# A graph network's gathers: GpSimd's loop of staged index columns against straight code that reads the full index table

## The diff under test

`gather_tiles` has no turns, no loop and no copies any more. All 416 pairs of a pass are written out, each with its constant wait values, and each gather takes its index column straight from the full table. The tile `stage` and the semaphore `staged` are gone. The order of the gathers, the ring, and what a pair waits for stay.

```diff
-def gather_tiles(nc, pool, idx, stage, staged, used, fetch):
-
-    def turn(i, half):
-        r = 2 * i + half
-        first = isinstance(r, int) and r == 0
-        nc.gpsimd.tensor_copy(stage[:, half, :], idx[:, bass.ds(2 * RING * r, 2 * RING)]).then_inc(staged, 1)
-        need_apart(pool, staged, r + 1)
-        for k in range(RING):
-            if not first:
-                for sem in used:
-                    need_apart(pool, sem, RING * (r - 1) + k + 1)
-            for j in range(2):
-                fetch(k, j, stage[:, half, 2 * k + j:2 * k + j + 1])
-
-    turn(0, 0)
-    turn(0, 1)
-    with pool.Fori(1, TURNS // 2) as i:
-        turn(i, 0)
-        turn(i, 1)
+def gather_tiles(nc, pool, idx, used, fetch):
+
+    for n in range(PAIRS):
+        for sem in used:
+            need_apart(pool, sem, n - RING + 1)
+        for j in range(2):
+            fetch(n % RING, j, idx[:, 2 * n + j:2 * n + j + 1])
...
-                gather_tiles(nc, pool, g.idx_x, stage, staged, (summed,), fetch)
+                gather_tiles(nc, pool, g.idx_x, (summed,), fetch)
...
-                gather_tiles(nc, pool, g.idx_kv, stage, staged, (weighed, weighed_too), fetch)
+                gather_tiles(nc, pool, g.idx_kv, (weighed, weighed_too), fetch)
```

More of the change, by code:

```diff
@@ L700, in gcn_edges @@
         rows = sb("gc_rows", [P, RING * 2 * D])
-        stage = sb("gc_stage", [P, 2, 2 * RING], I32)
         hot = sb("gc_hot", [P, RING, 2, P])
@@ L705, in gcn_edges @@
         place = sb("gc_place", [P, 2 * TILES])
-        staged, placed, hot_ready, summed, evacuated, cleared = (
-            sem("gc_staged"), sem("gc_placed"), sem("gc_hot_ready"), sem("gc_summed"), sem("gc_evacuated"),
+        placed, hot_ready, summed, evacuated, cleared = (
+            sem("gc_placed"), sem("gc_hot_ready"), sem("gc_summed"), sem("gc_evacuated"),
             sem("gc_cleared"))
@@ L1489, in attention_edges @@
         kv = sb("at_kv", [P, 2 * RING, SLOT])
-        stage = sb("at_stage", [P, 2, 2 * RING], I32)
         prod = sb("at_prod", [P, 2, GROUP * 2])
@@ L1514, in attention_edges @@
         hot_t_in = [sem(f"at_hot_t_in{b}") for b in range(2)]
-        staged = sem("at_staged")
         (t_cast, h_cast, stepped, multiplied, scored, weighed, weighed_too, evacuated, cleared) = (
```

## The program it belongs to

```python
h = x @ W                                            # layer 0: a GCN
msgs = h[src] * norm[:, None]
x = layernorm(x + segment_sum(msgs, dst))

for l in range(3):                                   # then three attention layers
    Q, K, V = typed transforms of x (4 node types)
    kt = typed transform of K[src] (3 edge types)
    scores = sum(Q[dst] * kt, -1) / scale * mu[edge_type]
    w = softmax of scores over the edges of one dst
    agg = segment_sum(V[src] * w, dst)
    x = layer_norm(x + agg @ Wo + bo)
    x = layer_norm(x + gelu(x @ w1 + b1) @ w2 + b2)
```

## Baseline

| | |
|---|---|
| median of 3 runs | 6563.27 us (6554.43 to 6564.42) |
| the profiled execution, first to last instruction (its span) | 6558.3 us |
| mean granted TensorE clock | 0.974 |
| PE, DVE, ACT, POOL busy, share of the span | 82%, 69%, 50%, 62% |
| mean busy share of the DMA engines in an attention pass | 0.80 |

### Its profile

The page is one execution under the profiler, slowest core; times in us unless marked ns, Lnnn a source line. Parts: engine busy times, 40 slices in busy tenths (PEclk is TensorE's granted clock), DMA queues, the critical chain, the costliest instruction groups (busy, mean ns, idle before and its releaser), DMA issues. The chain is left out here.

```text
span 6558.3 us, 128194 instructions
## 1 busy us (share of the span) xinstructions
PE 5376.9 (82%) x28010; PEld 4214.7 (64%) x28011; DVE 4522.3 (69%) x11029; ACT 3285.2 (50%) x10707; POOL 4047.3 (62%) x3930
## 2 busy tenths in 40 slices
PE   4566666697888888999888888889997888888897
PEld 3344444496666666788766666668896666666786
DVE  7433333356888888666488888876656888888697
ACT  0333333454666666323466666652244666666443
POOL 0677777546777777233577777743356777777343
PEclk9999999998999999999999999999998999999998
DMA  4444444578777777112887777741168777777111
GB/s 137 123 141 141 140 138 142 154 262 256 233 237 234 234 235 234 31 32 79 275 254 239 234 235 238 236 137 32 32 209 266 236 236 233 238 239 234 38 48 42
DMA packets 574994, 1165.93 MB, mean 178 GB/s; under 512 B 86616, under 2 KB 334128, under 8 KB 574752
## 3 DMA queue, kind: packets, MB, share of 16 engines
q0 software_dynamic: 239984, 774.78, 40.4%
q1 hardware_dynamic: 321359, 377.52, 17.5%
q10 hardware_dynamic: 13536, 12.33, 0.6%
HBM read 966.73 MB, written 204.00 MB: 179 GB/s over the span
## 5 line engine op out<-in xcount | busy, mean ns | idle before, releaser
L1621 POOL DMA_INDIRECT at_kv<-kv_table,at_stage x1664 | 1656.4, 995 | 545.0 <-issue 403.5
L1637 ACT COPY sums<-ps x2499 | 949.8, 380 | 1141.6 <-PE ps L1733 1116.8
L1718 PE MATMUL ps<-at_wv,at_hot 128*128 128x264 f32 x3328 | 1026.7, 403 | 348.5 <-ACT at_hot L1654 194.4
L1621 POOL DMA_INDIRECT at_kv_last<-kv_table,at_stage_last x832 | 824.7, 991 | 273.1 <-issue 205.4
L764 POOL DMA_INDIRECT gc_rows<-x_scaled,gc_stage x832 | 807.4, 970 | 269.9 <-issue 238.3
L1718 PEld LDWEIGHTS ps<-at_wv,at_hot 128*128 128x128 f32 x3328 | 515.1, 191 | 613.7 <-DVE at_wv L1820 354.4
L1733 PE MATMUL ps<-sums,at_hot_t 128*128 x3328 | 873.7, 386 | 26.7 <-DVE at_prod L1802 20.9
L825 PE MATMUL ps<-gc_rows,gc_hot 128*128 128x256 f32 x1664 | 552.4, 428 | 287.3 <-DMA gc_rows<-x_scaled,gc_stage 286.8
L1802 DVE TENSOR_TENSOR at_prod<-ps,at_kv 128x512 f32<-128x512 f32 x832 | 571.5, 687 | 285.5 <-DMA at_kv<-kv_table,at_stage 265.3
L1701 PE MATMUL ps<-zeros_b 128*128 128x264 bf16 x2508 | 695.8, 278 | 32.5 <-PEq L93 19.0
L1733 PEld LDWEIGHTS ps<-sums,at_hot_t 128*128 128x128 f32 x3328 | 579.2, 194 | 188.5 <-issue 19.9
(11 more groups left out here) (411 smaller groups left out, 10812.2 us busy)
## 6 DMA issues: line engine op xcount, KB each, us to landing
kv_table<-pj_v_next SPq DMA_DIRECT2D x98, 396.0 KB, 3.5
kv_table<-pj_k_next SPq DMA_DIRECT2D x98, 384.0 KB, 2.8
at_hot_t<-hot_columns SPq DMA_DIRECT2D x104, 256.0 KB, 4.2
at_kv<-kv_table,at_stage POOLq DMA_INDIRECT x1664, 3.8
at_hot<-hot_rows SPq DMA_DIRECT2D x104, 256.0 KB, 4.8
at_rec<-block_records SPq DMA_DIRECT2D x104, 226.0 KB, 4.1
kv_table<-pj_v SPq DMA_DIRECT2D x49, 396.0 KB, 3.2
kv_table<-pj_k SPq DMA_DIRECT2D x49, 384.0 KB, 2.6
```

Of the source, the lines that this page charges most:

```text
L1621: nc.gpsimd.indirect_dma_start(kv[:, 2 * k + j, :], None, g.tab_d.rearrange("t n c -> (t n) c"), bass.IndirectOffsetOnAxis(index, 0)).then ...
L1637: act.copy(dest, source).then_inc(evacuated, 1)
L1718: mm = t.matmul(own[j], hot[:, slot % HRING, j, :], wv[:, slot % WRING, j, :], start=False, stop=True, skip_group_check=True)
```

## Measured

The edit saved 1.0% of the run time.

| | before | after |
|---|---|---|
| median, us | 6563.85 (6554.43 to 6567.25, 4 runs) | 6495.85 (6492.89 to 6496.16, 4 runs) |
| the profiled execution: time, span | -, 6558.3 | 6496.16, 6494.4 |

The ratio is 0.990, with a 95% interval of 0.9886 to 0.9914: faster by 68 us. The forecast was 94 us (6469), with a range of 6452 to 6530. The sign and the range held; a good quarter of the gain is missing, and the question is where it went.

The account below looks back on a forecast made before the run. GpSimd's instruction stream was taken as the clock of all four passes. Savings of 2 x 24.4 + 24.3 + 20.5 = 93.6 us off the 6558.3 us span give 6464.7, plus 5.0 for the median: 6469 us, range 6452 to 6530.

Parts of the forecast that it names:

- The copies' price: Index copies in GpSimd's stream: removing them and their gaps saves 24.4 us in each of layers 0 and 1, 24.3 in the last.
- The code's length: GpSimd's code, now 832 written-out gathers a pass, must be fetched while running: 0 to 49 us a pass, taken as zero.
- rival 1: Slower: straight code is not fetched ahead all the way and GpSimd stops at ends of stretches, 6595 to 6667 us; chance 0.10.
- (b): Gathers read their index column from a table 832 wide instead of 64: 15 ns either way per gather, taken as 0.
- (a): Register arithmetic for wait values and the loop's compare and branch on GpSimd: taken as 0; 4 us a pass if it counted.
- rival 2: No change: few fetch stops or a slower read of the wide table eat most of the gain, 6550 to 6576 us; chance 0.04.
- Rival 3: GpSimd's wait on the ring replaces the copy, gathers starting only when VectorE frees the slot; about half left, 6516 us; chance 0.06.
- No second engine is within 24 us of the pace: After the change VectorE keeps 111 us of slack and TensorE 156 in an attention pass, so the gain reaches the end.
- Term (d): Gathers stretched to up to 1.44 us by something outside the copies: 32 us a pass, the same before and after.
- The GCN: GCN pass: 19.8 us from 25 heads of turns plus 0.7 us at the start, 20.5 us saved.

## Afterwards

### Why the prediction was right, and where it was off

**The copies' price: right.** 24.4 us a pass were worked out, and all that is no gather on GpSimd fell by 25.5 to 25.9, of which 1.3 is the gap without an owner. Gathers that are not stretched start 1.25 us apart through the whole pass, at every 32nd too. That the gain is the copies' is shown by the run with the copies kept (1.0002).

**The code's length, rival 1: out.** The page of the profile counts packets and megabytes of the instruction queue, first before and then after:

```profile
q14 instruction: 71, 0.57, 0.0%
```

```profile
q14 instruction: 110, 0.90, 0.0%
```

From 1660 to 2600 us, inside layer 0's pass, this queue has no packet before, and after it has 11, one every 84 us:

```profile
q14 instruction: 11, 0.09, 0.0%
```

So GpSimd's code came in beside the gathers, and no gap of microseconds stands in any pass. By the Trainium skill (Runtime: NRT & Kernel Launch, Instruction fetch mechanics) crossings between blocks of straight code are mostly hidden; the trace agrees. The prediction's estimate of 35 blocks from that page looks too high: by its block of 16 KiB the 0.33 MB more are, as an estimate, 20. The same page has a stall where a taken branch leaves the two blocks that are held. The prediction held that rule against the trace, but the loop of before is no case of it: its first branch back is at 1684 us, and no packet arrived from 1660 to 2600, so its code had stayed. No run here tests the stall.

**The wide table, (b), and register work, (a): right at 0.** The unstretched gather has 0.95 us still, and the gap 0.30. (There are 4 x 832 = 3328 gathers, not 3336; it changes nothing.)

**No change, rival 2: out.** Rival 3, the wait on the ring, is out by its own mark: one gap over 0.3 us a pass. Its core was nearer to the truth than 0.06 says: those behind could not follow far. But in the kernel after they did not stop GpSimd through the ring; with the gathers made shorter (one input) they did, for 74.8 us.

**"No second engine is within 24 us of the pace": this step failed.** VectorE's slack was read as the pass less its waits for gathers, 1109 - 138 = 971 us, and TensorE's as its idle time, 156 us. Neither is slack. A wait is put down to what came last; behind the 138 us for gathers lay waits for TensorE's transposes, which came next. The gathers moved up by 16 us in the pass of layer 0 altogether, and 104 us of those waits changed their name. TensorE's idle 156 us are in good part handovers with ScalarE and VectorE (92 and 77 us before, 117 and 47 after) that hardly shrink when gathers come sooner. Its real pace was measured, not computed: 1088 us in the mean with half the gathers, 18.5 under before, so 6 us of each 24.4 could not be had. The prediction had put this overlap at nothing lost.

**Term (d), the stretched gathers: mis-sized.** It was taken as 32 us a pass "before and after". Against each pass's median gather (946 to 957 ns) it was 34, 39 and 38 us before and is 50 after, in each. These 12 to 13 us in the mean are what the sum lacks: GpSimd's rows close with them, 254 + 839 = 1093 us, with one gap over 0.3 us. That the gathers by themselves stop at about there too is shown by the run without clears, 1084.5 to 1094.7 us.

So two limits stand within a few microseconds of each other, and removing either alone gives 3 or 4 us a pass (1093.3 to 1090.4 with no stretch, to 1089.2 with no clears). By their rows, both removed would let a pass fall to some 1048 us (254 + 794); that pair wasn't run together. What stays open is why the stretch grows when the copies go. The growth lies in the weighings: before, 123, 158 and 158 gathers of the three passes start inside one and are longer by 29, 32 and 31 us together; after, 157, 172 and 170 do, and are longer by 43 to 44 us. It changes from kernel to kernel: 839 us of gathers in the kernel after, 832 with ScalarE's order changed, 829 to 840 without clears. A drift that settles so that gathers and TensorE keep step would look like this, but that is argued and not shown.

**The range was partly luck.** 6496 lies in it because its upper end was drawn at 6530 for rival 3 and for stops of rival 1. Neither came; what the attention passes lack is the growth of term (d), which the sum had held constant, with the floor of the engines behind close under it.

**The GCN, 25.2 us instead of 20.5.** 1.2 us of the rest is one gap of 1.47 us at the 450th gather that is gone (below), 2.6 are gathers that were quicker by 3 ns each, and the remaining 0.9 is less than windows of different starts can tell.

### What to carry to other kernels

A wait's name is the last of several reasons: before you book an engine's wait as slack, ask how late the next reason was; running the kernel with half of the suspected engine's work shows the floor in one execution. A serial stream on GpSimd pays for each copy the copy, the wait and the round trip (0.95 us here), and straight code is a cheap way to be rid of it. When a gain stops short, look for two limits in the same place, and take each away alone and both together (the last was not done here).

### What the runs showed of the hardware

**A gather is held by a VectorE operation with two SBUF operands.** Timeline of the kernel after, around the weighing L1805:

```profile
2021.64 0.63 DVE L1805 TENSOR_TENSOR at_wv<-at_kv,at_weight 128x462 f32<-128x462 f32 x1
2021.82 1.28 POOL L1606 DMA_INDIRECT at_kv<-kv_table,idx_kv  x1 [0.30 <-issue]
...
2023.40 0.94 POOL L1606 DMA_INDIRECT at_kv<-kv_table,idx_kv  x1 [0.30 <-issue]
2023.78 0.63 DVE L1805 TENSOR_TENSOR at_wv<-at_kv,at_weight 128x462 f32<-128x462 f32 x1
...
2025.52 0.63 DVE L1805 TENSOR_TENSOR at_wv<-at_kv,at_weight 128x462 f32<-128x462 f32 x1
2025.90 1.07 POOL L1606 DMA_INDIRECT at_kv<-kv_table,idx_kv  x1 [0.30 <-ACT at_wv L1669]
```

The gather that starts 0.18 us into a weighing takes 1.28 us instead of 0.95, the one that starts 0.38 us into it 1.07. In both cases the 0.95 us count from about 0.13 us before the weighing's end (2022.27, 2026.15). The gather at 2023.40, which was there first, is not touched. It holds beyond these three. Of 157 gathers of this pass that start inside a weighing, 142 take over 1.0 us; of 185 that start inside the product (one operand in PSUM, 0.68 us) none does. With the one-input weighing, of 172 that start inside it none does, and the gathers' mean is 954 ns instead of 1009. The weighings make 43 of the pass's 50 us of stretch, small operations of VectorE (scans, and one tensor_scalar) nearly all of the rest. The Trainium skill has this (SBUF — State Buffer, SBUF: two separate sides): VectorE with two inputs from SBUF and a GpSimd operation that reads SBUF take a shared pair of ports from each other, as a lock, and whoever starts first keeps it. The trace agrees with the lock and with who gets it.

**One gap without an owner.** In each pass of the four kernels with copies the 450th gather, the second one of turn 14 (counted from 0), has a gap of 1.4 to 1.6 us instead of 0.3. Here it is in layer 0, before:

```profile
2112.04 0.98 POOL L1621 DMA_INDIRECT at_kv<-kv_table,at_stage  x1 [0.99 <-POOL at_stage L669]
2114.58 1.05 POOL L1621 DMA_INDIRECT at_kv<-kv_table,at_stage  x1 [1.56 <-issue]
```

It is in the run with written-out copies too, so it is not the loop's, and it is gone with the copies. No run here says what it is.

**The kernel before is uneven in time.** Before lies between 6534 and 6567 us over the jobs, after between 6493 and 6496 in its four runs. It is not the copies alone: with the copies and the one-input weighing four runs lie between 6521.87 and 6525.6. The kernels without copies spread by 3 to 9 us in four runs each, the one with the copies written out by 24 in ten. So the spread comes with copies and two-input weighing together; why is not shown.
